# One core, three fused layers: order of the first loads, their semaphores, and the slots of batch 1's front steps

### Which function is being tuned?

```python
x = x + 0.5 * ffn(layernorm(x))     # first: the change acts at its start
x = x + attn(layernorm(x))          # mid
x = x + 0.5 * ffn(layernorm(x))     # last

def ffn(x):                         # 16 query heads, 4 key/value heads of 64, window 128
    h = rmsnorm(x, attn_norm_w)
    q, k, v = split(h @ qkv_w + qkv_b)
    q, k = rope(q), rope(k)
    p = softmax_with_sink(mask(q @ k.T / 8), attn_sink)
    x = x + (p @ v @ proj_w + proj_b)
    h2 = rmsnorm(x, ffn_norm_w)
    w, e = softmax_top4(h2 @ gate_w + gate_b)
    return x + sum(w[j] * (silu(g) * u @ W_down[e[j]] for u, g = h2 @ W_up[e[j]]))
```

### Which lines change?

Loads are put in another order and under more semaphores. The first tokens have their own (`loaded_rows`), as have the identity and the columns (`loaded_ident`); tokens 4 and on have `loaded_stream`. SyncE issues the loads of the middle stage, with the tokens, in `load_rest`, behind the swaps of batch 0's last rope step. ScalarE issues the eight projection loads (`load_projection`, behind batch 0's `turn_x`) and the zeroing of the pads (`blank_pads`, before frame 6). DVE's preparations are split into `prepare_bias` (behind batch 0's norm) and `prepare` (before its first value step). The start pieces no longer hold batch 1's statistics, norm and transpose: those follow frames 0, 1 and 2, and batch 1's rope steps go to frames 3 to 7 in place of 0 to 4.

```diff
 FFN_START = [("stat", 0), ("norm", 0)] + [("step", n) for n in range(FFN_STEPS)] + \
-    [("added", n) for n in range(1 + G)] + [("stat", 1), ("norm", 1), ("ahead", 0)]
+    [("added", n) for n in range(1 + G)]
+SECOND_START = {0: [("stat", 1)], 1: [("norm", 1)], 2: [("ahead", 0)]}
...
             for step, slot in zip(self.front, at):
+                slot += 3 * int(alone and b == 1 and step[0] == "rope")
                 fronts.setdefault(8 * (b - 1) + slot, []).append((k, (b - 2 * k,) + step))
...
             for f in range(layers[0].frames()):
                 first(1, f)
+                for what in SECOND_START.get(f, ()):
+                    first(0, *what)
...
-        LOADS = 10, 11, 10
-        PREPARED = 15
+        LOADS = 6, 14, 9
+        PREPARED = 13
...
-            load(stream[:, 0:4, :], tokens[:, 0:4, :], loaded_first)
-            load(tb[:, T_ID:T_END], table[:, T_ID:T_END], loaded_first)
-            load(col[:, :], columns, loaded_first)
-            load(row[:, :], rows.broadcast_to([P, R_END]), loaded_first)
+            load(stream[:, 0:2, :], tokens[:, 0:2, :], loaded_rows)
+            load(tb[:, T_ID:T_ID + P], table[:, T_ID:T_ID + P], loaded_ident)
+            load(col[:, :], columns, loaded_ident)
             load(tb[:, T_FFN:T_MID], table[:, T_FFN:T_MID], loaded_first)
             load(wf[:, W_V:W_PROJ], ffn_w[:, W_SKIP + W_V:W_SKIP + W_PROJ], loaded_second)
+            load(row[:, :], rows.broadcast_to([P, R_END]), loaded_second)
+            load(mk[:, :], masks, loaded_second)
+            load(tb[:, T_ID + P:T_END], table[:, T_ID + P:T_END], loaded_second)
+            load(stream[:, 2:4, :], tokens[:, 2:4, :], loaded_second)
             load(wf[:, W_GATE:W_END], ffn_w[:, W_SKIP + W_GATE:W_SKIP + W_END], loaded_second)
+            def load_rest():
+                load(stream[:, 4:TILES, :], tokens[:, 4:TILES, :], loaded_stream)
+                for h in range(4):
...
+                load(tb[:, T_MID:T_ID], table[:, T_MID:T_ID], loaded_third)
...
+                sp.wait_ge(permuted, 128)
+                load(wm[:, M_O:M_END], by_half, loaded_third)
+                load(null_v[:, :], null_by_half, loaded_third)
...
                         if L.ffn and what[0] == "step" and L.front[what[1]][0] == "rope":
                             swap_pairs(0, L.front[what[1]][1])
+                            if L is layers[0] and L.front[what[1]][1] == L.ropes - 1:
+                                load_rest()
...
-            sp.wait_ge(cleared, 1)
             program(sp, attention, experts)
...
         def _(pe):
-            pe.wait_ge(loaded_first, 16 * LOADS[0])
-            pe.wait_ge(prep, PREPARED)
+            pe.wait_ge(loaded_ident, 32)
...
                         pe.wait_ge(*S.at("xT_ready", b + 1))
+                        if not later(b) and L is layers[0]:
+                            pe.wait_ge(loaded_first, 16 * LOADS[0])
...
                     frame = L.plan[what[0]]
+                    if what[0] == 0 and L is layers[0]:
+                        pe.wait_ge(prep, PREPARED)
...
                         if L is layers[0]:
+                            if n:
+                                dve.wait_ge(loaded_second, 16 * LOADS[1])
+                            else:
+                                dve.wait_ge(loaded_rows, 16)
                         statistics(n)
...
                         norm(n)
+                        if L is layers[0] and n == 0:
+                            prepare_bias()
                     else:
+                        if what == "step" and L is layers[0] and L.front[n] == ("value", 0):
+                            prepare()
...
-                    if f == 0 and L is layers[0]:
+                    if f == 2 and L is layers[0]:
+                        dve.wait_ge(loaded_stream, 16)
+                    if f == UNITS and L is layers[0]:
                         dve.wait_ge(loaded_third, 16 * LOADS[2])
-                        dve.wait_ge(loaded_second, 16 * LOADS[1])
...
-            act.wait_ge(loaded_first, 16 * LOADS[0])
-            act.wait_ge(prep, PREPARED)
...
+            act.wait_ge(loaded_ident, 32)
...
                         front(L, front_step, *what)
+                        if what == ("step", 0) and L is layers[0]:
+                            load_projection()
                         return
                     frame = L.plan[what[0]]
+                    if what[0] == 6 and L is layers[0]:
+                        blank_pads()
...
         def _(pool):
-            pool.wait_ge(cleared, 1)
-            pool.wait_ge(loaded_first, 16 * LOADS[0])
-            pool.wait_ge(prep, PREPARED)
+            pool.wait_ge(constants, 3)
...
                         pool.wait_ge(*S.at("x1_ready", 2 * b - 4))
+                    if not later(b) and L is layers[0]:
+                        pool.wait_ge(loaded_second, 16 * LOADS[1])
                     for t in range(2):
                         last = pool.tensor_tensor(base[:, b % 3, t, :], xn[:, t, :], row[:, R_PB:R_PB + D], ALU.add)
```

More of the change, by code:

```diff
@@ L252, with __init__ @@
 class Layer:
-    def __init__(self, ffn, signals, board, begin):
+    def __init__(self, ffn, signals, board, begin, alone=False):
         self.ffn, self.signals, self.board, self.begin = ffn, signals, board, begin
@@ L292, in __init__ @@
         self.plan, self.side = [], []
-        self.turned, self.result = {}, {}
+        self.turned, self.result, self.uses = {}, {}, {}
         self.ahead = [step for k, (b, *step) in fronts.pop(-1, [])]
@@ L307, in piece @@
             kind, arg = (self.front if what == "step" else self.ahead)[n]
+            self.uses[what, n] = len(self.side)
             self.side.append(self.bank_for(kind, self.freed_by(0, what == "ahead", kind, arg)))
@@ L513, in build @@
         ey = yraw[:, :, :].rearrange("p a b -> p (a b)").rearrange("p (s g d) -> p s g d", s=YSLOTS, g=GROUP)
+        loaded_rows = sem("loaded_rows")
+        loaded_stream = sem("loaded_stream")
+        loaded_ident = sem("loaded_ident")
+        constants = sem("constants")
         loaded_first = sem("loaded_first")
@@ L530, in build @@
         alone, shared_board = Board(), Board()
-        layers = [Layer(True, Signals(ffn_sems, {s: primed(s) for s in ffn_sems}), alone, 0),
+        layers = [Layer(True, Signals(ffn_sems, {s: primed(s) for s in ffn_sems}), alone, 0, True),
                   Layer(False, Signals(mid_sems, {s: primed(s) for s in mid_sems}), shared_board, 0),
@@ L583, in front @@
                 b = int(what == "ahead")
-                use = n + len(L.front) * b
+                use = L.uses[what, n]
                 kind, arg = (L.ahead if b else L.front)[n]
@@ L670, in _ @@
-            for c in (W_PROJ, W_PROJ + 4 * D):
-                for side in range(2):
[L672 to L686, removed]
@@ L687, in _ @@
-            sp.wait_ge(permuted, 128)
-            load(wm[:, M_O:M_END], by_half, loaded_third)
-            load(null_v[:, :], null_by_half, loaded_third)
+            def load_rest():
+                load(stream[:, 4:TILES, :], tokens[:, 4:TILES, :], loaded_stream)
+                for h in range(4):
+                    sp.dma_start(by_half.rearrange("(h g d) n -> h g d n", h=4, g=G)[h],
+                                 mid_w[:, M_O:M_END].rearrange("(s g m d) n -> s m g d n", s=2, g=G, m=2)[h // 2, h % 2]).then_inc(permuted, 16)
+                    sp.dma_start(null_by_half.rearrange("(h g d) n -> h g d n", h=4, g=G)[h],
+                                 rows[0, R_VN:R_VN + P].rearrange("(s g m d n) -> s m g d n", s=2, g=G, m=2, n=1)[h // 2, h % 2]).then_inc(permuted, 16)
+                load(tb[:, T_MID:T_ID], table[:, T_MID:T_ID], loaded_third)
+                for half in range(2):
+                    for kind in range(2):
+                        load(wm[:, 0:M_V].rearrange("p (m b c) -> p b m c", m=4, b=4)[:, 2 * half + kind, :, :],
+                             mid_w[:, 0:M_V].rearrange("p (m b c) -> p b m c", m=4, b=4)[:, 2 * kind + half, :, :], loaded_third)
+                for side in range(2):
+                    load(wm[:, M_V:M_O].rearrange("p (g s c) -> p s g c", g=G, s=2)[:, side, :, :],
+                         mid_w[:, M_V:M_O].rearrange("p (s g c) -> p s g c", s=2, g=G)[:, side, :, :], loaded_third)
+                sp.wait_ge(permuted, 128)
+                load(wm[:, M_O:M_END], by_half, loaded_third)
+                load(null_v[:, :], null_by_half, loaded_third)
@@ L1059, in _ @@
                         dve.sem_inc(sems[name], 1)
+            dve.memset(eps[:, :], EPS).then_inc(constants, 1)
+            dve.memset(minus_one[:, :], -1.0).then_inc(constants, 1)
+            dve.memset(minus_half[:, :], -0.5).then_inc(constants, 1)
+            dve.memset(earlier[:, :], 0.0).then_inc(prep, 1)
             dve.memset(nothing[:, :], 0.0).then_inc(padded, 1)
             dve.memset(row_out[:, :, :, :].rearrange("p a b c -> p (a b c)"), 0.0)
```

(51 more changed lines are left out.)

### What does the profiler show before the change?

One profiled execution on the slowest core, in us unless ns is written; L12 is line 12 of the kernel. 1 busy time (PEld: TensorE's weight loads), 2 busy tenths in 40 slices (PEclk: granted clock), 3 DMA queues, 4 the chain that ended last, 5 costly groups with the idle time before them and its releaser, 6 DMA issues.

```text
span 1205.2 us, 25061 instructions
## 1 busy us (share of the span) xinstructions
PE 985.2 (82%) x7868; PEld 710.6 (59%) x7868; DVE 826.1 (69%) x2032; ACT 558.7 (46%) x2140; POOL 546.2 (45%) x715
## 2 busy tenths in 40 slices
PE   2699999999866994799999989999999988387750
PEld 1466676666545884455555556676666765276640
DVE  4678898889543654588788878898889865143334
ACT  0256555555632331366666545655655565132210
POOL 0324564555542002655443232364555544367772
PEclk9699999999987998799999989999999999699985
DMA  8212232211003553100000011232221100133315
GB/s 238 88 51 81 85 112 87 67 41 52 28 19 81 143 150 89 31 21 24 24 19 13 19 44 45 82 112 85 89 75 50 58 20 24 54 93 95 96 48 174
DMA packets 98733, 84.60 MB, mean 70 GB/s; under 512 B 18408, under 2 KB 81525, under 8 KB 98608
## 3 DMA queue, kind: packets, MB, share of 16 engines
q1 hardware_dynamic: 70224, 56.42, 15.5%
q0 software_dynamic: 9216, 17.34, 4.6%
q10 hardware_dynamic: 19168, 9.25, 2.8%
HBM read 39.22 MB, written 24.91 MB: 53 GB/s over the span
## 4 chain that ended last, share of the span: by engine, by line
PE 48%; POOL 14%; issue 14%; DVE 12%; SPq 5%; ACT 4%; DMA 3%; POOLq 0%; DVEq 0%
PE ps L909 8%; PE ps L868 7%; PE ps L926 7%; PE ps L798 6%; POOL answers L1814 4%; PE ps L832 4%; POOL swapped L1738 4%; PE ps L1013 3%; PE ps L820 3%; PE ps L860 3%; ACT prob L1503 3%; DVE shift L1191 3%; POOL shared L1666 2%; DVE xn L1118 2%; PE ps L1030 2%
## 5 line engine op out<-in xcount | busy, mean ns | idle before, releaser
L1503 ACT ACTIVATE prob<-ps,shift 128x128 f32<-128x128 f32 (+1 forms) x768 | 311.9, 421 | 109.5 <-DVE shift L1191 108.7
L1191 DVE TENSOR_REDUCE shift<-ps 128x4 f32<-128x512 f32 (+1 forms) x192 | 182.3, 950 | 36.4 <-PE ps L868 24.8
L909 PE MATMUL ps<-tb,prob 128*128 128x128 f32 x1152 | 169.1, 283 | 0.0
L909 PEld LDWEIGHTS ps<-tb,prob 128*128 128x128 f32 x1152 | 124.9, 142 | 61.9 <-issue 55.4
L1503 ACT ACTIVATION_READ_ACCUMULATOR prob<-ps,shift 128x1 f32 x768 | 158.5, 206 | 0.0
L1196 DVE COPY pT<-ps 128x512 f32<-128x512 f32 x192 | 131.4, 684 | 32.6 <-PE ps L909 32.5
L1729 POOL DMA_INDIRECT routed<-row_out,row_at x128 | 128.9, 1007 | 28.2 <-issue 23.8
L1532 ACT ACTIVATE yraw<-ps 128x256 f32<-128x256 f32 x128 | 49.0, 383 | 156.8 <-PE ps L926 156.5
L926 PE MATMUL ps<-pT,v 128*64 128x256 f32 x768 | 112.2, 398 | 11.6 <-issue 8.6
L868 PE MATMUL ps<-keyT,qT 64*128 64x256 f32 (+1 forms) x1024 | 121.0, 356 | 0.0
L1814 POOL DMA_INDIRECT answers<-yraw,qT x96 | 94.4, 983 | 51.4 <-issue 28.0
(11 more groups left out here) (166 smaller groups left out, 1736.6 us busy)
## 6 DMA issues: line engine op xcount, KB each, us to landing
swapped<-rot_b SPq DMA_DIRECT2D x160, 128.0 KB, 2.1
qT<-routed SPq DMA_DIRECT2D x192, 68.0 KB, 1.9
shared<-in_w_up SPq DMA_DIRECT2D x32, 256.0 KB, 3.2
by_block<-yraw ACTq DMA_DIRECT2D x24, 256.0 KB, 2.3
shared<-in_w_down SPq DMA_DIRECT2D x32, 128.0 KB, 2.9
shared<-answers SPq DMA_DIRECT2D x8, 512.0 KB, 7.2
routed<-nothing ACTq DMA_DIRECT2D x1, 2244.0 KB, 10.3
routed<-row_out,row_at POOLq DMA_INDIRECT x128, 2.4
```

The source lines that it names most:

```text
L909: last = pe.transpose(ps[:, BANK_SIDE + bank, h * P:(h + 1) * P], prob[:, s % 4, h, c * P:(c + 1) * P], ident)
L1191: dve.tensor_reduce(shift[:, lt % 2, 4 * g:4 * g + 4], score_view(L, s, lt), AX.X, ALU.max, negate=True)\
L1503: last = act.activation(prob[:, s % 4, h, 0:keys(lt)], score_view(L, s, lt)[:, h, :], ACT.Exp, bias=shift[:, lt % 2, one:one + 1], accum_o ...
```

### What were the times without the change?

| what | us |
|---|---|
| the profiled execution: time | 1207.14 |
| the profiled execution: span | 1205.2 |
| PE busy over the span | 985.2 |
| DVE busy over the span | 826.1 |
| transpose of batch 0 starts on PE (L788) | 16.12 |
| its first rope matmuls start (L798) | 17.34 |
| its first sine product starts (L1138) | 19.45 |
| first add of a swapped part on GpSimd (L1650) | 31.81 |
| transpose of batch 1 (L788) | 41.23 |
| granted clock of TensorE, share of full, 29 to 44 us and 68 to 80 us | 0.50 and 1.00 |

### Faster or slower?

| | before | after |
|---|---|---|
| time, median (range), us | 1207.74 (1205.78 to 1211.78) | 1195.55 (1193.69 to 1199.92) |
| profiled execution: time and span, us | 1207.14, 1205.2 | 1194.81, 1193.0 |

A forecast was written before the change was run, and what follows sets the result against it. Until the first scores at 44.59 us no engine bounds the kernel, which waits for loads and the SyncE queue; from there PE does. Sum: 1207.0 - 18 + 1.5 = 1190.5 us, range 1186 to 1197.

The forecast's parts named there:

- The earlier first scores: At the start, before frame 0: the first scores were to start at about 26.5 us against 44.59, 18 us earlier.
- the forecast's path: Ahead of frame 0: GpSimd's base and four adds end near 25 us, then DVE's preparation, first scores at about 26.5 us.
- The place of the queue: SyncE's queue at the start: some thirty loads hold the first swap until 29.07 us; after the change about 13 us.
- What comes back: Frames 3 to 7 and batch 1's swaps: moved rope work where DVE may bind, late swaps and pads cost 1.5 us.
- the most dangerous place: Batch 1's swaps: held by SyncE's loads and the pads, they could stall frame 8 by over 20 us, for 1211 us.
- The rest of the kernel moves with the start: Everything behind the start: a chain that moves with it, with no further term in the sum.

### Why was the prediction right in its direction and range, and too high in its gain?

The forecast was 1190.5 us with a range of 1186 to 1197; measured were 1195.55, a gain of 12 us in place of 16.5.

**The main cause.** The kernel is faster by 12.2 us because the start no longer waits for loads that its first steps don't need and its SyncE queue is free for the first swaps. The statistics start at 4.60 us in place of 12.41 and the first swap at 15.56 in place of 29.07. With the loads and their waits changed alone, the kernel was 12.7 us ahead of the old one in every frame from 0 to 31 and took 1198.07 us against 1208.01. With the move of batch 1's front steps alone it took 1206.65 us against 1208.01, which the interval (ratio 0.9976 to 1.0006) can't tell from nothing. The executions of the changed kernel and of the one with the loads alone have means of 1196.2 and 1196.6 us: the move adds nothing that was measured to the net gain. Putting the late loads back ahead of the swaps takes 4.2 us of the gain away; how the rest divides among waits, order and issuing engine was not tested.

**The earlier first scores: right in size by two errors that partly cancelled, and by another path.** The forecast was 18 us, from 44.59 to about 26.5. They came at 25.10. The first sine product was forecast at 12 us and came at 14.66, since the first rope matmuls waited for ScalarE's weight loads: issued from 0.73 to 3.4 us, they had landed only at 12.35. In the kernel before, DVE's wait for the whole first group of loads, these five among them, ended at 10.32. The changed SyncE queue issues its ten loads in 5.3 us, and in the first 12 us the DMA queues move 231 GB/s in place of 193. This fits the Trainium skill, "DMA: Bandwidth & Descriptors", section "Issuing engines are not separate DMA queues", by which loads of both queues interleave on the same 16 engines; that the new order of the loads delayed the weights is likely, but no run tested it. On the other side, the second group of loads was complete at 16.0 us, not at 19 to 20: ScalarE issued the eight projection loads from 8.90 us in place of about 10, took 5.3 us where SyncE had taken 7.12, and the last landed within 1.8 us in place of 3.

The forecast let GpSimd's base and adds end last ahead of frame 0, near 25 us. With that group in at 16.0 us they no longer did. From 14.66 to 24.51 us the chain runs, almost without a gap, through DVE's ten pairs of rope products and its preparation, a sum that the forecast did not make. That 26.5 came so near to 25.10 is in part luck. Where the first swap goes out only at 20.82 us, the forecast's path does end last: the fifth rope step waits for the first add.

**The place of the queue: right.** The forecast named some thirty loads ahead of the first swap as one reason for the late start. With the late loads put back ahead of the swaps, the first swap went from 15.56 to 20.82 us and the kernel took 1199.75 us in place of 1195.55.

**What comes back: the step that failed.** The forecast put 1.5 us on what the move of batch 1 costs later, for DVE in frames 3 to 7 and for late swaps. Measured from frame 0 to frame 9 it is 7.7 us (19.42 us ahead, then 11.72), and 9.1 us from the peak in frame 1. Three parts can be told apart:

- Frames 1 to 3, 3.1 us, were not in the forecast at all. PE is at half clock (0.54 granted in 23 to 33 us) just as its attention work begins, and batch 1's transpose, its `xT` and the rope step behind it stand in one line. Before, part of that wait was spent ahead of the frames, and the clock was full again at frame 1. The clock's part can be estimated from pieces of the chain of waits (start, duration, engine, tile, line) at either level:

```profile
28.65 1.11 PE ps L918 x4
...
30.20 1.16 PE ps L877 x8
31.35 1.07 PE ps L935 x4
...
35.84 0.65 PE ps L877 x8
36.48 0.58 PE ps L935 x4
37.07 0.59 PE ps L918 x4
```

The three groups take 3.34 us at half clock and 1.82 at full clock, so about 1.5 of the 3.1 us would be clock. No run separated clock and line.

- Frames 3 to 7, 2.4 us: DVE is busy 11.87 of 12.00 us in 36 to 48 us, with the rope steps beside wider row maxima, and the chain of waits runs through it. This part was named, and is near the 1.5 us that was put on the whole.
- Frames 7 to 9, 3.7 us, were not in the forecast. Batch 1's last rope step took the first place of frame 7, so batch 2's transposes came behind the attention work, and PE waited 1.79 us for `xT`. Then it ran at half clock (0.57 in 61 to 65 us). With those transposes put directly behind the rope step, wait and half-clock stretch were gone, 3.4 us came back between frames 6 and 9, and the kernel took 1190.85 us. Two other kernels with the same wait, the one with the move of batch 1 alone and the one with the late loads ahead of the swaps, kept the full clock behind it and lost only 2.1 us there. So 2.1 us are the price of the late transposes, and 1.6 that of a half-clock stretch that came with them in this execution.

The swaps, which the forecast held for the most dangerous place (SyncE busy with the rest of the loads until about 39 us), cost nearly nothing. SyncE was through at 34.1 us, its first swap for batch 1 went out at 36.78, and between 24 and 70 us GpSimd waited 0.7 us in all for swapped data.

**The rest of the kernel moves with the start: nearly right.** From frame 9 (11.72 us) to the last row maximum of the first attention (11.67) the lead is kept, apart from a dip of 1.5 us at frames 59 to 61. Through the expert stage it changes by -0.7 us. Over the same stage the kernel with the loads alone lost 3.0 us and the one with the early transposes gained 0.6, so this stage varies by some us for reasons that no run here isolated. It accounts for about half of why the kernel with the loads alone, 1 us ahead at frame 9, is 3.3 us longer in its profiled execution (1198.07 against 1194.81 us); by the intervals of their ratios the two can't be told apart. Behind the last row maximum the changed kernel gains another 1.3 us, to 12.3 in the profiled executions.

### What carries over to other kernels?

A load semaphore that every engine waits for at the start costs what the slowest of its loads costs; give the first consumer its own, and keep out of a queue whatever stands ahead of the first transfer that the work itself needs. When steps are moved behind the point where the bound engine takes over, count them again in that engine's time: here moving one batch's front alone gained 9.25 us at the first scores, kept 3.1 at frame 9, and left nothing that could be measured in the time. And look at what the moved step pushes aside: one rope step in the first place of a frame delayed the next batch's transposes, which cost 2.1 us, where its own four matmuls take 1.03.

### What did the runs show of the hardware?

The same pause was followed by a half-clock stretch in one kernel and by none in two others. In the changed kernel PE was busy 2.21 of 4.00 us in 57 to 61 us, with one wait of 1.79 us, and then was granted 0.57 of full speed in 61 to 65 us, which is mostly the lower of its two levels (1.2 and 2.4 GHz); there the eight value-product matmuls (L935) took 1.98 us against 1.08 us in the frame before. With the late loads ahead of the swaps, and with the move of batch 1 alone, PE was busy the same 2.21 of 4.00 us with the same wait of 1.79 us, and was granted 1.00 in the 4 us behind it. The Trainium skill, "TensorE: Matmul & The Clock Gate", section "Part 1: The HAM clock gate", says that the clock follows how busy the engine has been recently. The changed kernel's trace agrees; the other two show that this pause need not bring the lower level. The stretch cost 1.6 us.

Such stretches also come and go where nobody changed the program. From frame 57 to frame 59 the changed kernel, the one with the move of batch 1 alone and the one with the late loads ahead of the swaps lose 1.5 to 1.6 us on the kernel before. Each was granted 0.83 in the 10 us around that place (297 to 307, 306 to 316 and 301 to 311 us), where the kernel before had 1.00 (308 to 318), and PE was busy 8.2 of these 10 us in all four. The kernels with the loads alone and with the early transposes had 1.00 there too, and lost nothing.

The start is not the same in each execution even where the program is: in two kernels with the same instructions up to frame 6 the first row maximum came at 26.37 and at 24.60 us, the latter with more of that stretch at the higher clock (0.66 against 0.54). Differences of under 2 us between two profiled starts can't be put down to an edit unless they arise at it, and even there a half-clock stretch can be 1.6 of them.
